# Idle products for TensorE in the last stage, a reordered value weight and padded dispatch rows in a one-core attention and expert block

### What is the reference?

```python
h = _layernorm(x) * (1 + ca) + sa
q, k, v = h @ Wq + bq, h @ Wk + bk, h @ Wv + bv          # 16 heads of 8 columns
attn = softmax(where(|i - j| <= half, q k^T / sqrt(8), -1e30))
x = x + ga * ((attn v) W_o by head @ Wfc + bfc)
h = _layernorm(x) * (1 + cb) + sb
score = relu(h @ rw1 + rb1) @ rw2 + rb2                  # the 2 best of 8 experts
out = sum over the 2 experts: gate * (relu(h @ W1[e] + b1[e]) @ W2[e] + b2[e])
x = x + gb * out
```

### What does the change do?

Three edits stand together. The value weight is copied once, by POOL, into `wv_of`, with its columns in the order in which V reads them, and V's products read the copy straight through; TensorE waits for the copy before its first group. Rows of `h_all`, `xs`, `padt` and the row tiles get 144 floats (576 bytes) instead of 130 (520 bytes); the added floats of `h_all` are set to 0 and those of `padt` to -1. Before the first `mixed`, TensorE does 20 products of the identity with itself, then waits until all scattered rows have landed, and does 14 more. Their results go to a bank that nobody reads before it is overwritten.

```diff
-XR = D + 2
+XR = D + 16
...
+        wv_of = s1("wv_of", [P, D])
...
                 e.tensor_scalar(bqs[:, :], bq_sb[:, :], -ISQ, None, ALU.mult).then_inc(p_w, 1)
+                e.tensor_copy(wv_of[:, :].rearrange("p (r d g) -> p r d g", r=4, g=HG),
+                              wv_sb[:, :].rearrange("p (g r d) -> p r d g", g=HG, r=4)).then_inc(p_w, 1)
...
-                        mm = e.matmul(pV[:, n * P:(n + 1) * P], hT[j % 2][:, n * P:(n + 1) * P], wv_sb[:, :].rearrange("p (g r d) -> p r d g", g=HG, r=4), start=True, stop=True)
+                        mm = e.matmul(pV[:, n * P:(n + 1) * P], hT[j % 2][:, n * P:(n + 1) * P], wv_of[:, :], start=True, stop=True)
...
-                e.wait_ge(p_w, 2)
+                e.wait_ge(p_w, 3)
...
+                    e.memset(h_all[:, :, D + 2:], 0.0).then_inc(p_cst, 1)
...
+            def idle_products(e, n):
+
+                for _ in range(n):
+                    e.matmul(pSc[:, 0, 0:P], ident[:, :], ident[:, :], start=True, stop=True)
...
-            N_CST = 7
+            N_CST = 8
...
-                e.memset(padt[:, :, D + 1], -1.0).then_inc(p_pad, 1)
+                e.memset(padt[:, :, D + 1:], -1.0).then_inc(p_pad, 1)
...
                 e.wait_ge(v_y.sem, (NF // 2) + RP)
+                idle_products(e, 20)
+                landed(e, NF)
+                idle_products(e, 14)
                 for c in range(NCH):
                     mixed(e, c)
```

### What does the profiler show before the change?

The page is one execution under the profiler, slowest core; times in us unless marked ns, Lnnn a source line. Parts: engine busy times, 40 slices in busy tenths (PEclk is TensorE's granted clock), DMA queues, the critical chain, the costliest instruction groups (busy, mean ns, idle before and its releaser), DMA issues.

```text
span 568.8 us, 16483 instructions
## 1 busy us (share of the span) xinstructions
PE 445.3 (78%) x5255; PEld 350.2 (62%) x5255; DVE 374.8 (66%) x1026; ACT 347.2 (61%) x1521; POOL 317.4 (56%) x456
## 2 busy tenths in 40 slices
PE   6998888888888888888387935369315999999936
PEld 5665666666666666665143415359215999999936
DVE  7766999999999999994933603265005545545574
ACT  3657999999999999996223512034002767755810
POOL 7865654557786688643555375502773445445450
PEclk9999999999999999998867965789656999999988
DMA  8341000000003001204111211102211222222536
GB/s 224 108 131 43 13 13 15 14 12 12 13 11 107 14 12 28 70 8 130 37 34 45 54 53 47 55 17 54 70 65 48 68 71 71 69 71 72 177 116 218
DMA packets 61517, 35.43 MB, mean 62 GB/s; under 512 B 25806, under 2 KB 57334, under 8 KB 61306
## 3 DMA queue, kind: packets, MB, share of 16 engines
q1 hardware_dynamic: 55834, 25.20, 16.8%
q0 software_dynamic: 4352, 8.99, 4.4%
q10 hardware_dynamic: 1248, 0.20, 0.2%
HBM read 20.05 MB, written 14.31 MB: 60 GB/s over the span
## 4 chain that ended last, share of the span: by engine, by line
PE 36%; ACT 20%; DVE 18%; issue 13%; another core or an unknown queue 10%; POOL 1%; DVEq 1%; ACTq 0%; POOLq 0%
ACT pr L1022 19%; PE pAm L1911 10%; DVE nmax L1089 7%; PE pSpm L1919 5%; PE pAm L1474 4%; PE pScm L1919 4%; PE pV L758 2%; PE pScm L1489 1%; DVE oT L944 1%; PE pQ L751 1%; PE pm L764 1%; PE pK L746 1%; DVE stat L1326 1%; PE pSpm L1481 1%
## 5 line engine op out<-in xcount | busy, mean ns | idle before, releaser
L1022 ACT ACTIVATE pr<-pS,nmax 128x136 f32<-128x136 f32 x512 | 185.0, 380 | 13.5 <-DVE nmax L1089 13.3
L1676 ACT ACTIVATE act<-pAm,w1t 128x128 f32<-128x128 f32 x288 | 82.1, 385 | 102.3 <-remote 48.5
L1022 ACT ACTIVATION_READ_ACCUMULATOR pr<-pS,nmax 128x1 f32 x512 | 108.7, 212 | 0.0
L1636 POOL DMA_INDIRECT y_scr<-ys,si x72 | 71.0, 986 | 66.6 <-DVE ys L1785 41.9
L1911 PE MATMUL pAm<-hgT,w1t 128*128 128x128 f32 x576 | 84.8, 290 | 20.5 <-issue 11.8
L1051 PE MATMUL pS<-kT,qbd 64*128 64x136 f32 x1024 | 93.8, 302 | 1.5 <-ACT pr L1022 1.2
L1911 PEld LDWEIGHTS pAm<-hgT,w1t 128*128 128x128 f32 x576 | 76.4, 204 | 21.7 <-issue 15.1
L1089 DVE TENSOR_REDUCE nmax<-pS 128x4 f32<-128x544 f32 x128 | 87.7, 685 | 3.0 <-PE pS L1055 2.3
L1097 DVE STREAM_TRANSPOSE prT<-pr 128x640 f32<-128x640 f32 x96 | 81.1, 845 | 8.7 <-ACT pr L1022 0.2
L1051 PEld LDWEIGHTS pS<-kT,qbd 64*128 64x128 f32 x1024 | 68.3, 186 | 14.8 <-ACT pr L1022 1.1
L1603 POOL DMA_INDIRECT xs<-h_all,pos_i x64 | 62.3, 973 | 19.5 <-issue 18.3
(11 more groups left out here) (299 smaller groups left out, 714.4 us busy)
## 6 DMA issues: line engine op xcount, KB each, us to landing
hg<-xs SPq DMA_DIRECT2D x72, 65.0 KB
vbd<-v_scr SPq DMA_DIRECT2D x132, 16.0 KB, 1.8
v_scr<-h_all SPq DMA_DIRECT2D x8, 256.0 KB, 2.3
h_all<-y_scr SPq DMA_DIRECT2D x8, 256.0 KB
w_all<-y_scr SPq DMA_DIRECT2D x8, 256.0 KB, 5.2
x_all<-in_L_attn_x SPq DMA_DIRECT2D x3, 512.0 KB, 6.3
w_all<-in_L_ffn_W SPq DMA_DIRECT2D x2, 768.0 KB, 4.8
w_all<-in_L_ffn_W SPq DMA_DIRECT2D x3, 512.0 KB, 5.2
```

The lines of the kernel that those rows point to most:

```text
L1022: e.activation(pr[:, n, to:to + SPAN], scored(j, gi)[:, lo:lo + SPAN], ACT.Exp, bias=nmax[:, k:k + 1], scale=-1.0, accum_out=rs[u][:, k:k ...
L1636: e.indirect_dma_start(out=y_scr, out_offset=bass.IndirectOffsetOnAxis(ap=si[:, j:j + 1].bitcast(U32), axis=0), in_=ys[j % R // 2][:, j % ...
L1676: e.activation(ac(u)[:, k, :], pU[u % W][:, k, :], ACT.Relu, bias=w1t[u // 2 % 4][:, u % 2, FF + D + k:FF + D + k + 1]).then_inc(a_up.sem, 1)
```

### How fast was the old version?

| what | value |
|---|---|
| median of three runs | 570.79 us (569.94 to 571.79) |
| time of the profiled execution | 570.57 us |
| span of its instructions | 568.8 us |
| PE, busy share of the span | 78% |
| DVE / ACT / POOL, busy share | 66% / 61% / 56% |
| mean granted TensorE clock | 0.907 of full |
| chain that ended last: PE, ACT, DVE | 36%, 20%, 18% of the span |

### What was expected?

TensorE was taken to bound the projections, ACT and DVE to set the pace from 45 to 100 us. V 4.4, rows 0 and idle products 0.3 made 4.7 us off 570.57: 565.9 us, range 562.4 to 568.4.

### What happened to the run time?

Run time went down by 1.0%.

| | median | lowest to highest | runs |
|---|---|---|---|
| before | 572.3 us | 569.49 to 578.0 | 20 |
| the change | 566.73 us | 563.31 to 572.62 | 20 |

The ratio is 0.9896, with a 95% interval of 0.9871 to 0.992: 1.04% faster, 4.6 to 7.4 us of 572.3.

The account below looks back on a forecast made before the run.

Parts of the forecast that it names:

- V in reading order: Projections: V's 8 passes take 0.89 us instead of 1.78; 4.4 us gained by the first scores, bounds 2.8 to 5.3.
- The upper bound of 5.3: Projections: V's gain in us if `half` waited for nothing, 6 x 0.89.
- rival 3: Projections: V's price isn't the step, leaving only the idle products' gain; 570.3 us, no change; chance 0.03.
- Rows of 576 bytes: POOL's indirect DMAs: dispatch time doesn't follow row size, stays about 973 ns; gain 0, bounds +-1 us.
- rival 5: POOL's indirect DMAs cost by the byte: 1078 ns a dispatch, 6.7 us more, 572.6 us; chance 0.04.
- Rival 4: Longer rows shorten the 27.71 us stall behind POOL's DMAs; even a fifth, 5.5, gives 560.4 us or less; chance 0.06.
- Idle products: Before `mixed`: clock falls anyway at about 549.5, but is full again for the chunks; gain 0.3 us.
- Rival 1: Before `mixed`: the clock stays full through the idle products; 1.9 us off instead of 0.3, 564.3 us; chance 0.17.
- Attention then runs as before, only earlier: After the projections: the first scores move from 46.25 to about 41.8 us and attention keeps its course.

Follow-up runs that it names:

- e7: The whole change with the product of `half` asked for in group 7 of the projections instead of group 6; 565.73 us, ratio 0.9868 to the kernel before.
- e9: The whole change with the `half` product in group 7 and VectorE's masks made after its copy of the last queries; 566.93 us, ratio 0.9966 to before.
- e1: The kernel before with only V's weight copied into reading order; 567.01 us, ratio 0.9935 to before.
- e8: The kernel before with rows of 768 bytes instead of 520, fills as in the change; 576.45 us, ratio 1.0073 to before.
- e3: The kernel before with only the 576-byte rows and their two fills; 576.85 us, ratio 1.0058 to before.
- e5: The change without its idle products (V's order and the longer rows); 565.34 us, ratio 0.9864 to before.
- e2: The kernel before with only the idle products (20, the wait for landed rows, 14); 576.93 us, ratio 1.0058 to before.
- e6: The change without its longer rows (V's order and the idle products); 564.94 us, ratio 0.9868 to before.
- e10: The change with 12 small memsets on POOL between the first and second train of 8 dispatches; 564.13 us, ratio 0.9895 to before.
- e11: The changed kernel run again, unaltered, for another profile; 564.21 us, ratio 0.99 to before.
- e4: The whole change plus 15 further idle products ahead of the wait for the last result; 566.55 us, ratio 0.9896 to before.
- e12: The change plus 15 idle products before the wait for the last result, and 4 instead of 14 after the rows land; 565.44 us, ratio 0.9928 to before.

### Why was the prediction right, and where it was not?

**The number.** 4.7 us of 570.57 is 0.82%; measured were 1.04%, 0.80 to 1.29. The forecast lies at the small end of the interval, and what may be missing, some 1 us, no run pins to a step. (For the 0.6 us in the upper end of the range the working names no term.)

**V in reading order: right, step by step.** 0.89 us; 4.48 us at the first scores where 4.4 was forecast, and 4.46 to 4.49 in seven other executions with V in reading order and `half` asked for in group 6. Groups 0 and 1 gave nothing: from the first product behind the warm-up (8.71 and 9.76) to the end of the transposes of group 3 it takes 13.8 us in both profiles, since POOL's rows hold it. The times of day that were given (18.5, 22.5, first scores near 41.8) missed by the 1 us that the warm-up products ran longer. TensorE waits 0.67 us for `half`, 0.9 was forecast. The upper bound of 5.3, "if `half` waited for nothing", is not to be had by asking later (e7, e9). With V alone faster by 0.65% (e1), rival 3 is out.

**Rows of 576 bytes: 0, right for POOL.** 980 ns, and 983 with 768 bytes (e8), so rival 5 fell by its own condition (1.04 us). Rival 4 fell too. The stall by POOL's DMAs in the chain of the change, against the earlier trace rows:

```profile
400.20 23.35 another core or an unknown queue
...
425.80 4.05 another core or an unknown queue
```

That is 27.4 us where it was 27.71 (and 30.6 with the rows alone, e3). Over the runs the rows cost nothing that shows beside V (e5); alone they measured 0.6% slower (e3), and that is not explained.

**Idle products: 0.3, right in working, in size not shown.** The clock fell 0.4 us ahead of the first product, stayed half for 3.4 us (3.76 was forecast), and `mixed` started at 558.00 (557.9 was forecast). From the last result to the end of `mixed` seven profiles with the 20 and 14 products (the change, e2, e6, e7, e9, e10, e11) have a mean of 16.80 us, five without (before, e1, e3, e5, e8) of 17.11: 0.3 us. But the seven run from 15.67 to 17.90, so that their mean falls on the forecast may be luck. Rival 1, the clock that stays, is what one of the seven showed. e6, by stretch:

```profile
540.00:541.00 1.00, 0.00 (x0) 0.00 (x0) 0.97 (x3) 0.00 (x0) 0.83 (x1) 1.00 0.64 197
...
543.00:544.00 1.00, 1.00 (x11) 1.00 (x10) 0.93 (x4) 0.00 (x0) 0.61 (x1) 1.00 0.65 197
```

There the end took 15.67 us, 1.0 less than before and not the 1.9 of rival 1: the 34 products take until 7.9 us after the last result, and the chunks' loads then hold `mixed` for half a us more. The price of rival 1 left out that the chunks must land: in e4, at full clock, the first was there 9.6 us after the last result. Where the clock fell the end took 16.45 to 17.90: the four with 16.45 to 16.71 had it back after 3.4 us, the two with 17.69 and 17.90 after 6.8, each time under the products. By the Trainium skill, TensorE: Matmul & The Clock Gate, Part 1, activity releases the throttle, and there the trace agrees. With work throughout the clock stayed full (e4).

**What failed is one sentence: "Attention then runs as before, only earlier".** It held to the first dispatch, 3.6 us earlier. Behind it I took the router stage for a fixed length, and it is none. In 14 profiled executions it took 28.2 to 29.0 us seven times, 31.6 to 36.6 the others, with no regard to the edits, and the same kernel showed 36.0 and 28.6; it went with the moment at which TensorE's clock came back. The first profile of the change had one of the long ones and showed no gain at all. The forecast was made against a single profile of before with a stage of 31.6, and was right over many runs since both kernels draw from that spread.

### What carries over to other kernels?

Here a float32 moving operand that is read with a step of 32 columns cost TensorE twice the time (1.78 us for 0.89), so a weight that is used for many groups is worth copying once into reading order; but follow the gain through each later gate, since here two of eight groups were held by POOL and one by a chain of single values, and 7.1 us became 4.5. Products that do nothing gave nothing here that the runs can tell, and in the one profile where they left 3.3 us without work ahead of the transfer (e12) the end was later than without any. And where one kernel's runs differ by 9 us, compare stages of several profiles before a saving of 5 us is called lost or won.

### What did the runs show of the hardware that was not expected?

- While POOL issues a train of 8 indirect DMAs, VectorE can stand still with all that the program makes it wait for done, for up to 9.8 us, and ScalarE too (at least 2.2 us in the first profile); both come back within 0.1 us of each other after the train's end (307.42 and 307.52; 309.20 and 309.30). How far VectorE and TensorE had come before it differs between executions of one kernel, and is worth 7 us.
- The router stage was shortest where TensorE's clock came back latest: 28.6 us with the clock back 7.3 us after the first dispatch (e11), 36.0 with it back after 4.3, for the same kernel.
- The first chunk of the joined rows landed 2.9 us after its load was issued before, and 4.5 and 4.8 us after in e12 and e4, where `mixed` waited for it.
- Around a stretch of 2.4 to 3.1 us without a product, TensorE's clock fell in six of the seven executions with the change's 20 and 14 products (1.8 to 3.3 us after the last product before it), and stayed full in one (e6, 3.1 us).
